# A decoder layer with routed experts on one core: expert tiles fetched by SyncE, scatters spaced out, order planned anew

### What is the reference?

```python
x = x + self_attention(layernorm(x))
x = x + cross_attention(layernorm(x), ctx, mask)
x = x + routed_experts(layernorm(x))   # top 2 of 8, per-expert K, V, F; scan over chunks
```

### Which lines change?

A tile's 128 rows lie one behind the other, so a plain transfer can read them once its first row is known. SP does this now. `gx` moves from POOL's queue to SP's: the same waits, then a load of the first row into a register, then a plain DMA of 128 rows. The row numbers of all partitions (`idg`) go, and the two small copies of `lg` become one into `eti`, which holds first row and weight offset.

The stage `scatter` is split in two, `sca` and `scb`, one indirect DMA each. For the first six batches (`APART`) each of them waits until the one before has landed. For batches 6 and 7 they follow on each other as before.

`Plan` gets the new stages, a few other costs (`LANDS` among them), another `SLACK` and a new set of `BIAS` numbers, so the order on every engine is another one.

```diff
-LATE, SP0 = 3, 24.0
+LATE, SP0, APART = 3, 24.0, 6
...
-        "gk": (0.99, 0.96), "gx": (0.99, 0.96), "mkb": (1.55, 1.52),
+        "gk": (0.99, 0.96), "mkb": (1.55, 1.52),
...
-        "qgf": (0.69, 0.66), "scatter": (2.27, 2.24), "set": (1.73, 1.7), "stats0": (0.87, 0.87),
+        "qgf": (0.69, 0.66), "sca": (1.0, 0.97), "scb": (1.28, 1.25), "set": (1.73, 1.7), "stats0": (0.87, 0.87),
...
+    "S": {"gx": (0.5, 0.5), "zero": (0.45, 0.45), "later": (0.7, 0.7), "kd": (0.35, 0.35), "out": (0.3, 0.3), "ldmask": (0.75, 0.75), "ldctx": (0.35, 0.35), "ldctxT": (1.8, 1.8)},
...
-SLACK = {"T": 0.0, "V": 0.05, "A": 0.0, "P": 0.94, "S": 0.0}
+SLACK = {"T": 0.11, "V": 0.22, "A": 0.0, "P": 0.3, "S": 0.0}
...
         for b in PAIRS[p]:
-            add("P", ("scatter", b), 1.05, r, [("V", ("pick", p)), ("V", ("y", b))]
-                + [("S", ("zero", i)) for i in range(NB)])
+            add("P", ("sca", b), 1.0, r, [("V", ("pick", p)), ("V", ("y", b))]
+                + [("S", ("zero", i)) for i in range(NB)] + ([("P", ("scb", b - 1))] if b < APART else []))
+            add("P", ("scb", b), 1.0, r, [("P", ("sca", b))] if b < APART else [("V", ("pick", p)), ("V", ("y", b))])
...
-        add("P", ("gx", t), 1.0, r - 80, [("T", ("x", t - RX)), ("V", ("lg", g))] + moved)
+        add("S", ("gx", t), 0.5, r - 80, [("T", ("x", t - RX)), ("V", ("lg", g))] + moved)
...
+                    e.load(first, eti[0:1, 0, t:t + 1])
+                    row = e.snap(first, min_val=0, max_val=NE * CAP - 128)
+                    e.dma_start(xs[:, t % RX, :], xs_d[bass.ds(row, 128), :]).then_inc(d_xs[t % RX], 16)
...
+                    if n and b < APART:
+                        e.wait_ge(d_sc[b % RY], 32 * (b // RY) + 16)
+                    elif 0 < b < APART:
+                        e.wait_ge(d_sc[(b - 1) % RY], 32 * ((b - 1) // RY) + 32)
```

More of the change, by code:

```diff
@@ L94 @@
 }
 BIAS = {
[L96 to L100, removed]
[8 rows of a table removed]
@@ L109 @@
-    "A": {"cpc": -737, "cross_q": 29, "dec": -499, "dre": -57, "es": 1542, "exc": 2002, "fT": -102, "fs": 163,
-          "kTx": -863, "late": 1233, "oTc": -2500, "oTs": -606, "onT0": -1555, "onT1": 15, "ones": 869, "q": -2296,
[3 rows of a table removed]
-    "S": {"kd": 33, "later": -7, "ldctx": 173, "ldctxT": 95, "ldmask": -2, "out": 327},
+    "T": {"G": -1661, "R": -2721, "Sc": -1793, "Ss": -3706, "at": -44, "cb": 768, "cnt": -110, "combine0": -291,
+          "combine1": 249, "cross_q": 404, "fo": 4000, "inf": 3506, "kTx": -3572, "logits": -918, "nrm0": -579,
+          "nrm1": 413, "okx0": 615, "okx1": -992, "onT0": -1233, "onT1": 54, "oproj0": -2821, "oproj1": -196,
+          "ovx0": -1071, "pb": 179, "pkf": 1013, "pvc": 152, "pvs": 78, "pvx": 1136, "qTx": 872, "qgT": -75,
+          "qk": -97, "regs": 1151, "siT": 3505, "sta": 290, "stx": 2249, "tm": -2465, "tpc": 972, "tqs": -425,
[5 rows of a table added]
+          "qk": -197, "rwa": 709, "rwb": -170, "sbs": 197, "si": 51, "slots": -292, "split": -290, "stats0": 1927,
+          "stats1": 488, "stats2": 48, "tb0": 2194, "tb2": 96, "tb3": 67, "tb4": 70, "tb5": 642, "tm": 214,
+          "v": 2189, "xn0": 2031, "xn1": 821, "y": -243},
@@ new lines @@
+    "A": {"cpc": -138, "cross_q": 58, "dec": 2180, "dre": -328, "e": -39, "es": 1133, "exc": 3211, "fT": -1023,
+          "fs": -765, "kTx": -410, "late": 401, "oTc": 85, "oTs": -4000, "onT1": 21, "ones": 59, "q": -12, "qTx": 92,
+          "qe": -28, "qgT": -55, "qx": -340, "rwe": 257, "siT": -595, "sp": 889, "x": -2959, "xnT0": -1912,
+          "xnT1": 2073, "xps": 290, "yT": -1467},
+    "P": {"W": 45, "fold": -42, "foldq": -15, "gk": -885, "mkb": -284, "qTf": 165, "qg": -532, "qgf": 499,
+          "scb": -292, "set": 50, "stats0": 819, "stats1": 1357, "xn0": -120, "xn1": -366},
@@ L115 @@
+    "S": {"gx": -162, "kd": -618, "later": 303, "ldctx": 122, "ldctxT": 17, "ldmask": -115, "out": 7, "zero": -80},
 }
-SLACK = {"T": 0.0, "V": 0.05, "A": 0.0, "P": 0.94, "S": 0.0}
+SLACK = {"T": 0.11, "V": 0.22, "A": 0.0, "P": 0.3, "S": 0.0}
 def kind(stage):
@@ L133 @@
 ENDS = {"S": "row", "cross_q": "half", "stx": "wide", "at": "half", "tm": "half", "pv": "column"}
-SWITCH, SHUN = 0.09, 0
+SWITCH, SHUN = 0.09, 0.0
 def modes(stage):
@@ L144 @@
            "VT": 0.146, "VV": 0.0, "PA": 0.1, "PT": 0.15}
-    LANDS = {"later": 8.0, "zero": 8.0, "gx": 3.2, "gk": 3.3, "scatter": 3.0, "kd": 2.5, "ldmask": 4.0, "ldctx": 3.0, "ldctxT": 4.0}
+    LANDS = {"later": 8.0, "zero": 8.0, "gx": 2.7, "gk": 3.3, "sca": 3.0, "scb": 3.0, "kd": 2.5, "ldmask": 4.0, "ldctx": 3.0, "ldctxT": 4.0}
     BOTH, SELF, CROSS = ("S", "max", "pv", "oT"), ("sb", "tq", "xp"), ("ex", "tp", "cp")
@@ L301, in router @@
         self.norm(2, b, r, [("V", ("oproj", 1, b))])
-        add("V", ("y", b), 0.43, r, [("P", ("stats", 2, b)), ("P", ("scatter", b - RY))])
+        add("V", ("y", b), 0.43, r, [("P", ("stats", 2, b)), ("P", ("scb", b - RY))])
         add("T", ("yT", b), 0.2, r, [("V", ("y", b)), ("T", ("logits", b - 2))], ("A", ("yT", b)))
@@ L349, in tile @@
         add, g = self.add, TG[t]
-        moved = [("P", ("scatter", b)) for b in range(LISTS[g][0])]
-        add("P", ("gx", t), 1.0, r - 80, [("T", ("x", t - RX)), ("V", ("lg", g))] + moved)
-        add("T", ("x", t), 0.2, r - 40, [("P", ("gx", t)), ("T", ("pvx", t - 2))], ("A", ("x", t)))
+        moved = [("P", (k, b)) for b in range(LISTS[g][0]) for k in ("sca", "scb")]
+        add("S", ("gx", t), 0.5, r - 80, [("T", ("x", t - RX)), ("V", ("lg", g))] + moved)
+        add("T", ("x", t), 0.2, r - 40, [("S", ("gx", t)), ("T", ("pvx", t - 2))], ("A", ("x", t)))
         add("A", ("x", t), 0.37, r - 40, [("T", ("x", t))])
@@ L560, in decoder_kernel @@
         epow = sbuf(root, "epow", [S, 1])
-        eti = sbuf(root, "eti", [1, NT], i32)
+        eti = sbuf(root, "eti", [1, 2, NT], i32)
         one8 = sbuf(root, "one8", [128, NE])
@@ L733, in _ @@
         def _(e):
+            first = e.alloc_register("first_row")
             def load_mask(b):
@@ L798, in _ @@
                     e.dma_start(kd_d[128 * t:128 * t + 128, :], kd[:, t % RD, :]).then_inc(d_kd[t % RD], 16)
+                elif what == "gx":
+                    g = TG[t]
+                    if t == 0:
+                        e.wait_ge(l_zero, 16 * NB)
+                    if t == GT0[g]:
+                        e.wait_ge(v_li, 6 * g + 6)
+                        for i in range(RY):
+                            e.wait_ge(d_sc[i], 32 * len(range(i, LISTS[g][0], RY)))
+                    if t >= RX:
+                        e.wait_ge(t_xT, t - RX + 1)
+                    e.load(first, eti[0:1, 0, t:t + 1])
+                    row = e.snap(first, min_val=0, max_val=NE * CAP - 128)
+                    e.dma_start(xs[:, t % RX, :], xs_d[bass.ds(row, 128), :]).then_inc(d_xs[t % RX], 16)
                 else:
@@ L978, in _ @@
                     e.wait_ge(v_li, 6 * b + 6)
-                    e.load(regs[GT0[b]:GT0[b] + 2], eti[0:1, GT0[b]:GT0[b] + 2])
+                    e.load(regs[GT0[b]:GT0[b] + 2], eti[0:1, 1, GT0[b]:GT0[b] + 2])
                 else:
@@ L996, in _ @@
                         if t + 2 < NT and TG[t + 2] == TG[t]:
-                            e.load(regs[t + 2:t + 3], eti[0:1, t + 2:t + 3])
+                            e.load(regs[t + 2:t + 3], eti[0:1, 1, t + 2:t + 3])
                     elif what == "pvx":
@@ L1768, in _ @@
                     e.tensor_tensor(xbo[:, b, :], src, rw_sb[:, 1 + k, :], ALU.add).then_inc(p_xb[k], 1)
-                elif what == "scatter":
+                elif what == "sca" or what == "scb":
+                    n = int(what == "scb")
                     if b == 0:
@@ L1773, in _ @@
                     e.wait_ge(v_pk, 3 * POF[b] + 3)
[L1774 to L1777, removed]
+                    if n and b < APART:
+                        e.wait_ge(d_sc[b % RY], 32 * (b // RY) + 16)
+                    elif 0 < b < APART:
+                        e.wait_ge(d_sc[(b - 1) % RY], 32 * ((b - 1) // RY) + 32)
+                    e.indirect_dma_start(
+                        out=xs_d.ap(), out_offset=bass.IndirectOffsetOnAxis(ap=idu[:, n, b:b + 1], axis=0),
+                        in_=y[:, b % RY, :], in_offset=None).then_inc(d_sc[b % RY], 16)
                 else:
@@ L1780, in _ @@
                     b, j = t // 2, t % 2
[L1781 to L1794, removed]
+                    if what == "W":
                         if t == 0:
```

13 lines of the change are left out of this document (5 added, 8 removed), and 20 rows, old and new, of tables (BIAS, COST).

### What did one profiled run look like?

The page is one execution under the profiler, slowest core; times in us unless marked ns, Lnnn a source line. Parts: engine busy times, 40 slices in busy tenths (PEclk is TensorE's granted clock), DMA queues, the critical chain, the costliest instruction groups (busy, mean ns, idle before and its releaser), DMA issues.

```text
span 425.5 us, 11266 instructions
## 1 busy us (share of the span) xinstructions
PE 397.6 (93%) x3867; PEld 297.5 (70%) x3867; DVE 305.3 (72%) x988; ACT 288.9 (68%) x782; POOL 155.3 (37%) x214
## 2 busy tenths in 40 slices
PE   7979999999897899999998995998999999999995
PEld 5767687778666677676776554565567888878884
DVE  3866788688799686877675785596475866798762
ACT  4122677969688388799998574576888756568642
POOL 3503323031247053342015587485203343424220
PEclk9996999999999699999999897899999999999999
DMA  6949546335344321131002044334535223031201
GB/s 193 192 141 306 200 166 182 118 117 169 107 136 152 94 39 40 38 103 30 34 13 73 22 146 139 105 128 149 163 127 180 86 57 87 12 100 44 68 16 39
DMA packets 21190, 45.87 MB, mean 108 GB/s; under 512 B 2792, under 2 KB 12104, under 8 KB 21136
## 3 DMA queue, kind: packets, MB, share of 16 engines
q1 hardware_dynamic: 17680, 33.84, 25.4%
q0 software_dynamic: 3056, 10.10, 8.2%
q10 hardware_dynamic: 400, 1.22, 0.9%
HBM read 26.80 MB, written 18.35 MB: 106 GB/s over the span
## 4 chain that ended last, share of the span: by engine, by line
PE 65%; DVE 12%; POOL 7%; DMA 6%; issue 6%; ACT 2%; SPq 1%; POOLq 0%; DVEq 0%; ACTq 0%
PE ps L814 48%; PE ps L817 17%; POOL xs_d L1775 3%; DVE sc L1238 2%; DMA xs<-xs_d,idg 2%; POOL Wb L1807 2%; DMA xbo<-in_x 2%; DVE y L1271 1%; DMA kv<-kd_d,idk 1%; DMA kd_d<-kd 1%; POOL xs L1791 1%; DVE kd L1422 1%; POOL st L1736 1%; DVE wc L1456 1%; DMA xs_d<-y,idu 1%
## 5 line engine op out<-in xcount | busy, mean ns | idle before, releaser
L1571 ACT ACTIVATE sc<-sc,nm 112x375 f32<-112x375 f32 x128 | 74.2, 610 | 1.4 <-DVE nm L1238 1.2
L1238 DVE CUSTOM_DVE_ANT_0 sc<-ps,mkb 112x375 f32<-112x375 f32 x128 | 64.6, 541 | 11.5 <-PE ps L814 11.4
L814 PE MATMUL ps<-wm,xsT 128*128 x168 | 63.5, 515 | 2.1 <-DVE kd L1425 1.7
L817 PE MATMUL ps<-cst,sc 112*125 112x112 f32 x384 | 55.7, 282 | 1.0 <-ACT pT L1579 0.5
L817 PEld LDWEIGHTS ps<-cst,sc 112*125 112x125 f32 x384 | 47.4, 188 | 12.0 <-issue 7.7
L1579 ACT ACTIVATE pT<-ps 125x448 f32<-125x448 f32 x96 | 51.2, 545 | 6.8 <-PE ps L817 6.4
L814 PEld LDWEIGHTS ps<-wm,xsT 128*128 128x128 f32 x168 | 30.8, 197 | 23.6 <-issue 21.8
L1565 ACT ACTIVATE pT<-ps 112x448 f32<-112x448 f32 x32 | 17.1, 544 | 36.2 <-PE ps L817 32.1
L1245 DVE TENSOR_REDUCE nms<-ps 112x2 f32<-112x224 f32 x64 | 22.4, 382 | 12.8 <-PE ps L814 12.7
L814 PE MATMUL ps<-cxT,cqT 32*112 32x375 f32 x256 | 28.8, 518 | 0.4 <-DVE nm L1238 0.4
L1775 POOL DMA_INDIRECT xs_d<-y,idu x16 | 16.8, 1051 | 28.0 <-DVE idu L1327 24.5
(11 more groups left out here) (236 smaller groups left out, 969.9 us busy)
## 6 DMA issues: line engine op xcount, KB each, us to landing
kd_d<-kd SPq DMA_DIRECT2D x21, 384.0 KB, 2.6
xs_d<-xs SPq DMA_DIRECT2D x8, 896.0 KB, 4.7
wm<-in_wmoe SPq DMA_DIRECT2D x8, 768.0 KB, 5.0
cxp<-in_ctx SPq DMA_DIRECT2D x8, 420.4 KB
cxT<-in_ctxT SPq DMA_DIRECT2D x32, 93.8 KB, 3.4
mki<-in_mask SPq DMA_DIRECT2D x8, 164.1 KB, 4.8
out<-xbo SPq DMA_DIRECT2D x8, 112.0 KB, 1.9
cst<-in_consts ACTq DMA_DIRECT2D x1, 634.0 KB, 9.1
```

The source lines that it names most:

```text
L814: return e.matmul(o, l, r, start=start, stop=stop)
L817: return e.transpose(o, i, ident[0:n, 0:n])
L1238: e.tensor_tensor_reduce(sc[:, m % RS, j, :], ps[0:S, bk, 0:NK], mkb[:, b % 2, :], 1.0, 3e38, ALU.add, ALU.min, nm[:, m % RS, j:j + 1]).th ...
L1571: e.activation(sc[:, n % RS, j, :], sc[:, n % RS, j, :], ACT.Exp, bias=nm[:, n % RS, j:j + 1], scale=-1.0).then_inc(a_ex, 1)
```

### How fast was the old version?

| what | value |
|---|---|
| median of 3 runs | 423.24 us (422.21 to 424.0) |
| the profiled execution | 427.35 us, its span 425.5 us |
| PE busy | 397.6 us, 93% of the span |
| DVE, ACT, POOL busy | 305.3, 288.9, 155.3 us |
| PE clock granted, mean | 0.971 of full speed |
| transfers of DMA | 45.87 MB, 108 GB/s in the mean |

### Did it help?

The edit saved 1.5% of the run time.

The changed kernel takes 418.11 us in the median of 10 runs, the kernel before 424.15 us in 10 runs beside it: a ratio of 0.9847 (95% interval 0.9814 to 0.988), so 6.5 us (5.1 to 7.9) or 1.5% faster. The forecast was 417.1 us, a gain of 6.1. Ratios leave out the few executions that fell into a slower state, such as one of 423.62 us of after, so they can differ a little from the medians.

A forecast was written before the change was run, and what follows sets the result against it. PE, busy 93% of the span, was taken as the bound, with its gaps and lost clock. Terms 1.0 + 5.1 + 0 + 0 = 6.1 us took the median from 423.24 to 417.1 us; range 409.5 to 426.5.

The forecast's parts named there:

- The gap at `W`: PE's 0.98 us idle before `qTx` at 250.06, where `W` stands behind two gathers on POOL: gain 1.0 us.
- the second of the two cases: Batch 7's scatters come up by the 2.3 us POOL saves, to 250.6; the third list's first tile is there at 258.0.
- The hole of the third list: PE's 3.46 us wait for that list's first tile at 263.24, plus slow clock 1.34 and 0.28 us: gain 5.1 us.
- The landing: SP's plain transfer of a tile taken to land in 2.4 us, bounds 1.9 to 3.4 us.
- The register load: SP's load of a tile's first row before each transfer: no cost taken, bounds nothing to 1.4 us.
- Scatters one by one: Landing waits in the first six batches' scatters, 3.53 us a step: cost 0, bounds -1.9 to +4 us.
- the chain of 233.9 us: First list: early `pick`, last scatter landed at 230.5, plus 0.97 and 2.4 us, puts its first tile at 233.9.
- Hidden behind attention: Scatter steps of batches 0 to 3 have tens of microseconds until a tile needs them, so no cost.
- The rival of the held POOL: Statistics of batch 6 or 7 wait behind a scatter, third list one 3.53 us step late: 426.0 us, chance 0.16.
- The new order: New order on every engine, not readable from rows: counted 0, bounds -5 to +5 us.
- The price of the collision: DVE's `y` beside POOL's folds at 134.77: 2.46 us wait plus 2.6 us clock; rival, 5.1 us more, 412.0, chance 0.10.
- The rival of the stores: Earlier expert tiles wait on DVE's `kd` and its stores, some 4 us of gain return: 421.1 us, chance 0.14.

The follow-up runs named there:

- the transfers alone: Kernel before, its order kept, with only the 21 gathers moved from POOL's queue to SP as plain transfers, no landing waits: 422.05 us, ratio 0.9915.
- the fetches ahead of the stores: Order of before with SP's plain transfers, the last list's second and third tile fetches put before two `kd` stores: 419.32 us, ratio 0.9873.
- the run in the old order: Kernel before with only the landing waits between scatters added, its order and gathers kept: 448.7 us, ratio 1.0554.

### Why the prediction came out, and which steps of it missed

The total (6.1 us forecast, 6.5 measured) and the sign were right. Several terms were not, and that they cancelled was luck.

- **The gap at `W`, 1.0 us.** Right: it is gone in after and in the transfers alone. But the sum counts it beside a hole reckoned with PE's work ending at 259.78; with the gap gone that work ends at 258.8, and a tile at 260.2 would leave a hole of 1.4 us and not 0.4. Both gains count in full only if the scatters come up, the second of the two cases. In the transfers alone they did, to 249.21 and 250.54.
- **The hole of the third list, 5.1 us.** Right in after: 3.46 us of waiting and the slow twelve matmuls are gone. But the step said that this follows with POOL's order as it is, and there the transfers brought 3.6 us in all. The claim that held less than it said is "a store in front of a fetch costs only where none is ahead, at the first tile of a list". The second tile of a list has none ahead either. It cost 2.61 us of waiting and a slow start; with the fetches ahead of the stores 5.4 of the 6.1 us were there.
- **The landing, 2.4 us.** It was 2.0 in the median, near the lower bound of the stores. The landing of the last scatter before it, taken as 2.56 us, took 3.35. The Trainium skill (page "DMA: Bandwidth & Descriptors", section "Issuing engines are not separate DMA queues") says that DMAs from all issuing engines run on the same 16 DMA engines, and that issuing from several at once saves only the time of issuing. The prediction took from this a landing of 3.4 us for a new issuer; the measured 2.0 us decides. This does not test the rule, since the new transfer is also a plain one and not an indirect one.
- **The register load.** I bounded it by 1.4 us and took nothing. The row below gives 0.27 us; a fetch with its load comes each 0.84 us, which is less than the 1.88 us of a tile's group of matmuls. The same page of the Trainium skill, section "Latency and other measured facts", puts the least at some 0.6 us; the trace shows less than half of that.

The instructions of that line of the kernel after (ns min/median/max, first and last start):

```profile
L812 SPq TENSOR_LOAD <-eti x21: 263/267/747, 220.1 to 282.8; - x21
```

- **Scatters one by one.** A step was put at 3.53 us and measures 3.44, 3.35 and 3.44. That `pick` goes ahead of the maxima was read rightly from the ranks: `idu` of batches 4 and 5 is done 0.9 us after `cum`, at 206.33. It came another 10 us earlier than I had it, as attention was shorter and planned otherwise. So PE does not wait for the first list's tiles at all, and the chain of 233.9 us that I worked out never decided.
- **"Hidden behind attention".** That sentence on the steps of batches 0 to 3 looked at the tiles alone. What stands behind a waiting scatter is the next batch's statistics, and by the run in the old order that costs 23.5 us. The rival of the held POOL named the mechanism and priced one step, 3.5 us, at the last batches. In its size and in its place it was far off. In after the statistics are planned in between, and leaving the waits out changes nothing that can be measured.
- **The new order, 0 us.** Alone it measures 1.1 us slower, and its interval holds no change, so the term was right as a number. It is a balance of two things: PE reaches the first tile 4.3 us earlier, and its waits for tiles there and at the third list, and for `kv`, eat that up. Only with transfers that do not stand in POOL's queue does the start stay early. The price of the collision, 5.1 us from a wait and a clock, measures 6.6 us (4.4 to 8.8), with the smaller collision at 113.84 in it; I had it as a rival of 0.10 that would come on top, to 412.0. The large collision is gone in after, and the total was still 418: it was given back.
- **Given back.** I had named a stretch from the first tile to the scan some 6 us shorter as a sign of being right, and new gaps in the scan as one of being wrong. Both came: the stretch shrank by 10.2 us (71.4 to 61.3), and 5.7 us were lost after it. Of these, 3.0 us are idle time, 1.9 of them in waits for `kv`, and 2.7 us are more busy time at a mean clock of 0.98 in place of 1.00 (0.83 from 290 to 300 us; the second trace of after has 1.00 there). Some of the lead was also missed earlier, as PE idles between 215 and 230 us. The rival of the stores had this size (4 us) and another place: the wait for `kd` fell from 1.36 to 0.55 us, and it is the gather of its stored rows that is late. The chain of waits after shows it:

```profile
242.22 3.35 DMA xs_d<-y,idu
...
277.88 4.11 DMA kd_d<-kd
...
284.21 5.61 DMA kv<-kd_d,idk
```

The first row is the landing of batch 7's last scatter, used above. The store takes 4.11 us, against 2.7 in the median of the page, and the gather of its rows 5.61, the longest of 16 with a median of 3.9. Why they are slow there was not tried. Nor was it settled how much of the idle time from 215 to 230 us is owed to the early router and how much to the single waits of 0.4 to 1.6 us there.

So the sum came out by two misses against each other, which is luck: 3.6 us where 6.1 were counted for the transfers in the order as it was, and an order that brings nothing alone but makes the same transfers worth 7.8 us.

### What carries over to other kernels?

A transfer that moves to another in-order queue is worth what it no longer stands behind, less what it now stands behind: list both for the second and third transfer of a burst too, not for the first alone. A wait put into a queue is priced by what is queued after it, and by who waits for that: the same four lines cost 23.5 us in one order and nothing in another. And a rare long instruction beside a neighbour's burst (`y` at 3.67 us, 0.41 in the median of its line) is worth looking at before the whole plan: holding the burst for half a microsecond brought 6.6 us, and with the transfers 10.7.

### What was unexpected in the hardware?

- A plain transfer of 128 KB on SP lands in 1.9 to 3.4 us, median 2.0; the gathers of the same rows on POOL took 2.6 to 4.7, median 3.4.
- A scatter issued upon the landing of the one before goes out 3.35 to 3.44 us after it in after's batches 4 and 5. In the old order with waits the steps of the first pair are 5.98, 3.37 and 2.82 us. Why was not tried.
- Folds beside `y` slow it and are not slowed: four take 3.55 us beside it and 3.56 without it, `y` 3.67 and 0.41. It did not get done between two folds: it ended 0.16 us after the last of the four, and in after a `y` beside a single fold ends 0.14 us after that one (143.58 + 1.01 against 143.54 + 0.91).
